# Expert slots in two levels, with early return gathers, and attention statistics in pairs

### What does this kernel compute?

```python
# x: (8, 512, 128) fp32
def ffn(x):                       # mixture of 8 experts, one per token
    xn  = rms_norm(x) * scale
    ids = argmin(dist2(xn, centroids))
    for e in range(8):
        a, g = split(xn @ up_w[e])            # 128 -> 512
        y = (a * silu(g)) @ down_w[e]         # 256 -> 128
        out = where(ids == e, y, out)
    return out + x

def attention(x):                 # linear recurrence along the 512 tokens of a batch
    r, k, v = split(x @ W_rkv + b); r = sigmoid(r); k = exp(k)
    u1, u2 = scan(lam, k * v), scan(lam, k)   # y[t] = lam * y[t-1] + u[t]
    return (u1 + gamma * k * v) / (u2 + gamma * k + 1e-6) * r @ W_o + b_o

x = x + 0.5 * ffn(layernorm(x))
x = x + attention(layernorm(x))
x = x + 0.5 * ffn(layernorm(x))
```

### Which lines change?

Slots are dealt in two levels. Every expert first gets the tiles that its tokens of batches 0-3 need; then every expert gets the tiles that its other tokens still need. The number of tiles stays 39, and tokens of batches 0-3 lie in the first 23 of them. The return gathers of batches 0-3 wait for the first 8 stores and follow the last row gather; those of batches 4-7 wait for all 13. The ring of gathered rows has 14 places instead of 6. The constants of attention are made on DVE between the tiles of the expert stage, one piece a tile. The x1 arguments and rows are made for two batches at a time, one iteration earlier.

```diff
@@ -45,8 +45,8 @@
 
 ROUND = 1.5 * 2.0 ** 23
 
-GATHER_BUFS = 6
-X1_GROUPS = ((0, 1), (1, 2), (2, 3), (3, 4), (4, 6), (6, 8))
+GATHER_BUFS = 14
+X1_GROUPS = ((0, 2), (2, 4), (4, 6), (6, 8))
 XT_BUFS = 3
 HT_BUFS = 4
 DOWN_LAG = 4
@@ -57,6 +57,10 @@
 OUT_GROUPS = SLOT_TILES // OUT_GROUP
 X_GROUPS = 4
 X_TILES = TILES // X_GROUPS
+EARLY = B // 2
+EARLY_TILES = EARLY * BT
+EARLY_SLOTS = EARLY_TILES + E - 1
+EARLY_STORES = -(-EARLY_SLOTS // OUT_GROUP)
 ROW_GROUPS = 2
 ROW_TILES = TILES // ROW_GROUPS
 ROW_BATCHES = B // ROW_GROUPS
@@ -216,9 +220,11 @@
         csum = sb("csum", [P, E, TILES])
         slot = sb("slot", [P, E, TILES])
         up_flat = up_raw[:, :, :].rearrange("p e h -> p (e h)")
-        tile_start = sb("tile_start", [P, E])
-        tiles_f = sb("tiles_f", [P, E])
-        tile_end = sb("tile_end", [P, E])
+        tile_start = sb("tile_start", [P, 2, E])
+        tiles_f = sb("tiles_f", [P, 2, E])
+        tile_end = sb("tile_end", [P, 2, E])
+        late_step = sb("late_step", [P, E])
+        late_slot = sb("late_slot", [P, E, TILES - EARLY_TILES])
         pos = sb("pos", [P, TILES])
         hi_f = sb("hi_f", [P, TILES])
         pos_i = sb("pos_i", [P, TILES], I32)
@@ -226,7 +232,7 @@
         lo = sb("lo", [P, TILES], BF16)
         src_sum = sb("src_sum", [P, SLOT_TILES])
         src_tok = sb("src_tok", [P, SLOT_TILES], I32)
-        past = sb("past", [1, SLOT_TILES, E])
+        past = sb("past", [1, SLOT_TILES, 2 * E])
         exp_f = sb("exp_f", [1, SLOT_TILES])
         exp_i = sb("exp_i", [1, SLOT_TILES], I32)
 
@@ -504,9 +510,9 @@
                     pool.indirect_dma_start(slot_dram, bass.IndirectOffsetOnAxis(ap=pos2[:, t:t + 1], axis=0),
                                             rows_out[:, t, :], None).then_inc(scattered[g], 16)
 
-            def gather_y(t):
-
-                pool.indirect_dma_start(x1[:, t, :], None, y_dram,
+            def gather_y(t, stores):
+
+                pool.indirect_dma_start(x1[:, t, :], None, y_dram[0:OUT_GROUP * P * stores, :],
                                         bass.IndirectOffsetOnAxis(ap=pos_i[:, t:t + 1], axis=0)
                                         ).then_inc(y_gathered[t // BT], 16)
 
@@ -527,14 +533,17 @@
                 gather_x(j)
             pool.memset(rows_out[:, :, TOKEN + 1:ROW_W], 0.0).then_inc(tokens_filled, 1)
             pool.iota(rows_out[:, :, TOKEN:TOKEN + 1].bitcast(I32), [[P, TILES]], base=0, channel_multiplier=1).then_inc(tokens_filled, 1)
-            for s in range(OUT_RING):
-                pool.wait_ge(y_stored[s], 16 * sum(1 for g in range(OUT_GROUPS) if g % OUT_RING == s))
-            def gather_tiles(t0, t1):
-
-                for t in range(t0, t1):
-                    gather_y(t)
-
-            gather_tiles(0, B * BT)
+            def stores_landed(n):
+
+                for s in range(OUT_RING):
+                    pool.wait_ge(y_stored[s], 16 * len(range(s, n, OUT_RING)))
+
+            stores_landed(EARLY_STORES)
+            for t in range(EARLY_TILES):
+                gather_y(t, EARLY_STORES)
+            stores_landed(OUT_GROUPS)
+            for t in range(EARLY_TILES, TILES):
+                gather_y(t, OUT_GROUPS)
             pool.wait_ge(tokens_filled, 2)
             for b in range(GROUPS2[-2][0]):
                 scatter_rows(b)
@@ -754,8 +763,8 @@
             for i in range(B + 3):
                 if 1 <= i <= B:
                     keys(i - 1)
-                if i <= 4:
-                    seed_x1(i)
+                if i in (0, 1, 3, 5):
+                    seed_x1((i + 1) // 2)
                 if i < B:
                     normalise(i)
                 if 1 <= i <= B:
@@ -764,8 +773,6 @@
                     xa_copy(i)
                 if i in (5, 7, 9):
                     seed_x2((i - 5) // 2)
-                if i == 5:
-                    seed_x1(5)
                 if 6 <= i:
                     normalise_ffn(i - 6)
                 if i == B + 2:
@@ -964,17 +971,29 @@
 
                 step.after(step.mark(v.tensor_tensor_scan(csum2, within[:, :, :].rearrange("p e t -> p (e t)"), total, 0.0,
                                                           ALU.mult, ALU.add)))
-                counted = step.mark(v.tensor_scalar(tiles_f[:, :], csum[:, :, TILES - 1], (P - 1) / 2, 1.0 / P,
-                                                    ALU.add, ALU.mult))
-                step.mark(v.tensor_tensor(slot2, csum2, rank_ps[:, 0:TILES * E], ALU.add))
-
+                counted = step.mark(v.tensor_scalar(tiles_f[:, :, :], csum[:, :, EARLY_TILES - 1::TILES - EARLY_TILES].rearrange("p e l -> p l e"),
+                                                    (P - 1) / 2, 1.0 / P, ALU.add, ALU.mult))
+                ranked = step.mark(v.tensor_tensor(slot2, csum2, rank_ps[:, 0:TILES * E], ALU.add))
+
+                late = slice(EARLY_TILES, TILES)
+                wide = [P, E, TILES - EARLY_TILES]
                 step.after(counted)
-                step.after(step.mark(v.tensor_scalar(tiles_f[:, :], tiles_f[:, :], ROUND, ROUND, ALU.add, ALU.subtract)))
-                step.after(step.mark(v.tensor_tensor_scan(tile_end[:, :], ones_f[:, 0:E], tiles_f[:, :], 0.0,
+                rounded = step.mark(v.tensor_scalar(tiles_f[:, :, :], tiles_f[:, :, :], ROUND, ROUND, ALU.add, ALU.subtract))
+                step.after(rounded)
+                is_late = step.mark(v.scalar_tensor_tensor(late_slot[:, :, :], tiles_f[:, 0, :].unsqueeze(2).to_broadcast(wide), float(P),
+                                                           slot[:, :, late], ALU.mult, ALU.is_le))
+                step.after(step.mark(v.tensor_tensor(tiles_f[:, 1, :], tiles_f[:, 1, :], tiles_f[:, 0, :], ALU.subtract)))
+                step.after(step.mark(v.tensor_tensor_scan(tile_end[:, :, :].rearrange("p l e -> p (l e)"), ones_f[:, 0:2 * E],
+                                                          tiles_f[:, :, :].rearrange("p l e -> p (l e)"), 0.0,
                                                           ALU.mult, ALU.add)))
-                step.after(step.mark(v.tensor_tensor(tile_start[:, :], tile_end[:, :], tiles_f[:, :], ALU.subtract)))
-                step.after(step.mark(v.scalar_tensor_tensor(slot[:, :, :], tile_start[:, :].unsqueeze(2).to_broadcast([P, E, TILES]),
-                                                            float(P), slot[:, :, :], ALU.mult, ALU.add)))
+                started = step.mark(v.tensor_tensor(tile_start[:, :, :], tile_end[:, :, :], tiles_f[:, :, :], ALU.subtract))
+                step.after(started)
+                step.mark(v.scalar_tensor_tensor(slot[:, :, :], tile_start[:, 0, :].unsqueeze(2).to_broadcast([P, E, TILES]),
+                                                 float(P), slot[:, :, :], ALU.mult, ALU.add))
+                step.after(step.mark(v.tensor_tensor(late_step[:, :], tile_start[:, 1, :], tile_end[:, 0, :], ALU.subtract)))
+                step.after(step.mark(v.scalar_tensor_tensor(late_slot[:, :, :], late_slot[:, :, :], float(P),
+                                                            late_step[:, :].unsqueeze(2).to_broadcast(wide), ALU.mult, ALU.mult)))
+                step.after(step.mark(v.tensor_tensor(slot[:, :, late], slot[:, :, late], late_slot[:, :, :], ALU.add)))
                 step.after(step.mark(v.tensor_tensor(slot2, slot2, onehot[:, :, :].rearrange("p e t -> p (e t)"), ALU.mult)))
                 step.after(step.mark(v.tensor_reduce(pos[:, :], slot[:, :, :].rearrange(by_token), axis=AX.X, op=ALU.add)))
 
@@ -998,8 +1017,8 @@
                                     ALU.is_equal).then_inc(in_slot_ready, 1)
 
                 counted = step.mark(v.tensor_tensor(
-                    past[:, :, :], iota_tile[0:1, :, 0:E],
-                    tile_end[0:1, :].unsqueeze(1).to_broadcast([1, SLOT_TILES, E]), ALU.is_ge))
+                    past[:, :, :], iota_tile[0:1, :, 0:2 * E],
+                    tile_end[0:1, :, :].rearrange("p l e -> p (l e)").unsqueeze(1).to_broadcast([1, SLOT_TILES, 2 * E]), ALU.is_ge))
                 if f == 0:
                     up_low(2)
                     up_low(3)
@@ -1010,6 +1029,7 @@
                 v.tensor_scalar(src_tok[:, :], src_sum[:, :], -1.0, 0.0, ALU.add, ALU.max).then_inc(route_ready, 1)
                 step.after(counted)
                 step.after(step.mark(v.tensor_reduce(exp_f[:, :], past[:, :, :], axis=AX.X, op=ALU.add)))
+                step.after(step.mark(v.scalar_tensor_tensor(exp_f[:, :], past[:, :, E - 1], -float(E), exp_f[:, :], ALU.mult, ALU.add)))
                 v.tensor_scalar(exp_i[:, :], exp_f[:, :], float(E - 1), None, ALU.min).then_inc(experts_ready, 1)
 
             def experts(f):
@@ -1053,6 +1073,8 @@
                         x_lo(j + 2)
                     if f == 0 and j >= DOWN_LAG:
                         y_moments(j - DOWN_LAG)
+                    if f == 0:
+                        attention_constants(j)
 
             def set_up():
```

(64 more changed lines are left out.)

### What does the profiler show before the change?

How to read it: one execution, slowest core, us unless ns; L and a number is a source line. 1 busy time by engine, 2 the same in 40 slices (tenths; PEclk the granted TensorE clock), 3 DMA queues, 4 the chain that set the end, 5 groups by cost and what they waited for, 6 DMA issues and landing times. The chain is left out here.

```text
span 309.5 us, 5714 instructions
## 1 busy us (share of the span) xinstructions
PE 252.8 (82%) x1349; PEld 186.5 (60%) x1349; DVE 197.3 (64%) x710; ACT 193.3 (62%) x503; POOL 153.9 (50%) x181
## 2 busy tenths in 40 slices
PE   3994078999999942675993999999975799999991
PEld 2994064877989730232442565565652589999991
DVE  4986873767777671154663489789995756556651
ACT  2469305878888730555544548757466488888880
POOL 7350027665666207777720000543646676666666
PEclk9999999999999995877998999999997589999998
DMA  6999202345335512222210000100115444521100
GB/s 188 265 321 176 51 3 58 71 73 98 87 82 96 71 57 53 53 53 46 53 28 0 0 2 1 38 32 19 48 40 146 115 143 130 142 71 45 42 27 11
DMA packets 27879, 23.49 MB, mean 76 GB/s; under 512 B 4538, under 2 KB 24137, under 8 KB 27848
## 3 DMA queue, kind: packets, MB, share of 16 engines
q1 hardware_dynamic: 23304, 13.86, 17.9%
q0 software_dynamic: 4544, 9.26, 13.1%
HBM read 13.18 MB, written 10.38 MB: 76 GB/s over the span
## 5 line engine op out<-in xcount | busy, mean ns | idle before, releaser
L504 POOL DMA_INDIRECT slot_scratch<-rows_mem,pos x32 | 32.7, 1020 | 61.7 <-DVE pos L913 47.8
L1028 DVE TENSOR_TENSOR hid<-up_ps,silu 128x256 f32<-128x256 f32 x78 | 33.1, 424 | 39.7 <-ACT silu L607 39.7
L493 POOL DMA_INDIRECT gathered<-xn_scratch,src_tok x39 | 37.0, 949 | 42.8 <-DVE src_tok L1010 22.7
L1429 PEld LDWEIGHTS y_ps<-down_half,ht 128*128 128x128 f32 x312 | 45.5, 190 | 8.5 <-issue 2.9
L1429 PE MATMUL y_ps<-down_half,ht 128*128 x312 | 48.1, 277 | 0.3
L517 POOL DMA_INDIRECT out<-rows_mem,x_xn x36 | 35.4, 982 | 17.2 <-issue 14.8
L599 ACT ACTIVATE xt_hi<-tr,cols 128x128 fp32r<-128x128 f32 x78 | 28.6, 367 | 24.0 <-PE tr L1393 23.8
L509 POOL DMA_INDIRECT x_xn<-y_scratch,pos_i x32 | 32.3, 1008 | 22.7 <-DMA y_scratch<-y_out 13.2
L1402 PE MATMUL up_ps<-up_hi,xt_hi 128*128 x78 | 38.9, 499 | 3.6 <-DVE xt_lo L1019 3.6
L607 ACT ACTIVATE silu<-up_ps 128x256 f32<-128x256 f32 x78 | 29.9, 384 | 6.4 <-PE up_ps L1404 6.4
L1019 DVE SCALAR_TENSOR_TENSOR xt_lo<-tr,cols,xt_hi 128x128 fp32r<-128x128 f32 x78 | 27.1, 349 | 9.1 <-ACT xt_hi L599 9.0
(11 more groups left out here) (245 smaller groups left out, 541.7 us busy)
## 6 DMA issues: line engine op xcount, KB each, us to landing
x_xn<-slot_scratch SPq DMA_DIRECT2D x39, 72.0 KB, 2.0
y_scratch<-y_out SPq DMA_DIRECT2D x13, 201.0 KB, 3.4
xn_scratch<-rows_mem SPq DMA_DIRECT2D x8, 260.0 KB, 7.6
x_xn<-in_L_attn_inputs SPq DMA_DIRECT2D x8, 256.0 KB, 4.4
up_raw<-in_L_ffn_up_w SPq DMA_DIRECT2D x1, 2048.0 KB, 9.2
slot_scratch<-empty_row SPq DMA_DIRECT2D x9, 72.0 KB, 7.7
gathered<-xn_scratch,src_tok POOLq DMA_INDIRECT x39, 2.8
out<-rows_mem,x_xn POOLq DMA_INDIRECT x36
```

The source lines that it names most:

```text
L493: pool.indirect_dma_start(gathered[:, j % GATHER_BUFS, :], None, xn_dram, bass.IndirectOffsetOnAxis(ap=src_tok[:, j:j + 1], axis=0)).then_ ...
L504: pool.indirect_dma_start(slot_dram, bass.IndirectOffsetOnAxis(ap=pos2[:, t:t + 1], axis=0), rows_out[:, t, :], None).then_inc(scattered[g ...
L1028: v.tensor_tensor(hid[:, n % HID_BUFS, :], up_ps[n % 2][:, 0:HID], silu[:, n % 2, :], ALU.mult).then_inc(hid_ready, 1)
L1429: last = mm(y_ps[n % 2][:, 0:D], ht[:, n % HT_BUFS, c * P:(c + 1) * P], down_half[:, at], start=c == 0, stop=c == 1)
```

### How fast was the old version?

| what | value |
|---|---|
| median of 3 runs | 311.23 us (308.56 to 313.69) |
| span of the profiled execution | 309.5 us |
| PE busy | 252.8 us (82%) |
| DVE busy | 197.3 us (64%) |
| ACT busy | 193.3 us (62%) |
| POOL busy | 153.9 us (50%) |

### What did the forecast say?

The prediction took the idle seam before attention, where return gathers are awaited, and TensorE's waits for normalised rows as the cost: 311.2 - 9.4 - 1.0 - 7.3 + 1.5 = 295.0 us, between 288 and 302.

### Faster or slower?

Change in run time: -7.2%.

The change takes the time from 310.79 us to 288.76 us (median of four runs, 288.49 to 289.84). The ratio is 0.9285, with a 95% interval of 0.925 to 0.932. The profiled execution after has a span of 286.8 us, against 309.5 us before. The forecast was 295.0 us, between 288 and 302, so the result lies inside the range, 0.8 us above its lower end.

The account below looks back on a forecast made before the run.

Parts of the forecast that it names:

- the seam between the stages: Between first expert stage and attention: early gathers let DVE reach the x1 statistics at 112.3 instead of 121.70, 9.4 us less.
- the warm-up matmuls: Twelve half-clock matmuls between x1 statistics and first attention transpose: without the 10 us idle before them, about 1 us less.
- the order of the statistics: Early attention: x1 arguments in pairs, one iteration ahead, remove TensorE waits of 3.12 and 5.29 us; 7.3 of 8.4 counted.
- the longer routing: Routing: some five more dependent DVE operations and wider counts for the expert list, which releases TensorE; 1.5 us more.
- The 16 early gathers: End of first expert stage: gathers of batches 0-3 (20 us) fit beside the last 15 expert tiles on GpSimd.
- Batches 4 and 5: Attention: batches 4-7 are gathered from 115.4 us on, so these two are there near 128, before their iteration.
- The ring: First expert stage: the deeper ring lets GpSimd's row gathers run ahead, giving room for early gathers; no separate gain counted.
- The strongest way to the other side: Seam: early gathers late, first pair waits for eight gathers, 5 us more, plus 1.5 routing: about 318 us; slower given 0.02.

### Why the forecast of 295 us was right, and 6 us too high

The measured cause has two parts. First, the return gathers of the first four batches run, for the most part, inside the first expert stage, so attention starts when the stage ends: with that alone undone the kernel took 305.17 us against 288.76, 16.4 us more. Second, the x1 statistics are made in pairs of batches, one iteration before they are needed: with that alone undone it took 299.21 us, 10.4 us more. These are not parts of one sum with the total of 22 us, since the pieces need each other. A pair of batches wants eight gathers, which is costly only when they are late. The early gathers need the deeper ring of gathered rows: with 6 places instead of 14 it took 293.85 us, 5.1 us more.

The forecast was a sum: the seam between the stages, the warm-up matmuls, the order of the statistics, and the longer routing. Point by point:

- **The seam would lose 9.4 us of waiting for gathers, and the warm-up matmuls in it about 1 us.** Right in size, and for the 9.4 us in mechanism. From the end of the last measured tile to the first attention transpose the kernel needed 14.31 us before and 3.92 us after, 10.39 us less: DVE begins the x1 statistics 9.49 us earlier against that mark, and the step from there to the transpose fell from 4.90 to 4.00 us. This last 0.9 us is not simply faster warm-ups. Before, they took 4.95 us at half clock and the transpose followed at once; after, they run beside the end of the stage (from 110.11, 2.75 us), and the transpose waits 1.98 us for ACT's normalised rows. That DVE's attention constants no longer stand between the last tile and the statistics is part of it: with them put back there the first transpose came 3.12 us later, but the whole kernel took only about 1.1 us more, compared at the same mean clock.
- **The 16 early gathers would fit beside the last 15 expert tiles.** This step was wrong. Twelve of them had started when the stage ended at 110.93 us; the last started at 115.88 us. The first gather came at 97.14 us, because it stands behind the 39 row gathers (the last at 93.56) and behind the eighth store, on which GpSimd then waited another 2.00 us. Only the first pair of batches was there in time; DVE waited 5.44 us for the second. The forecast survived because attention needs one pair to start; nothing in it had counted on that. The wait for the second pair did cost something: with the constants put back, DVE waited 2.08 us instead of 5.44 and the 3.12 us by which attention started late had become 1.07 us at the second expert stage, so about 2 us of the wait lay on the path.
- **Batches 4 and 5 would be there near 128 us, before their iteration.** Nearly. The late gathers follow the early ones, so they began at 117.13 us and not at 115.4, and the last of the pair's eight started at 125.86 us. Such a gather landed 2.4 to 3.2 us after its issue, and DVE read the third pair at 130.09 us without a wait. That leaves 1 to 2 us.
- **The order of the statistics, 7.3 us.** Right in mechanism, 1.7 us too small. The two waits of TensorE for normalised rows fell from 3.12 and 5.29 us to 0.60 and 0.29 us, 7.5 us together, and the stretch from the first transpose to the second expert stage shrank by 9.03 us (113.90 to 104.87). With the old order and early gathers it took 114.42 us, and with the new order and late gathers 107.08 us, so this gain belongs to the order. The forecast had counted the waits alone. In that stretch TensorE's idle time fell by 7.7 us (18.4 to 10.7), about the waits, and its busy time for the same matmuls by 1.3 us (95.51 to 94.21): the four transposes behind the longer wait, for instance, took 1.12 us before and 0.66 after.
- **Routing, 1.5 us more.** Right: the first up product comes 1.70 us later.
- **Left out of the sum: the expert stage.** It is 3.06 us shorter (63.10 to 60.04). The ring was seen only as what lets GpSimd run ahead. But TensorE had waited 7.0 us in this stage for gathered rows, and after the change 1.3 us. In the kernel before, the deeper ring alone took 1.5 us off the program (309.47 against 310.94). In its profiled execution the first three tiles ran at half clock; from the eighth up product on the stage took 50.76 us there, against 53.93 before and 50.51 after. So the ring accounts for nearly all of this gain. Why the kernel with the change and a ring of 6 needs 51.99 us for the same part, and not 53.9, stays open.
- **Left out of the sum: the second expert stage.** Nothing changed in it, and it took 67.08 us instead of 69.00. Its first products ran at half clock for two tiles, where before it was four and part of a fifth. Nothing that the change does is known to bring this 1.9 us; as far as the runs show it is luck of the profiled execution.
- **The strongest way to the other side, 318 us: the early gathers are late, and the first pair waits for eight gathers instead of four.** Its condition was tried nearly as stated: with no return gather before the end of the stage and pairs of batches, the time was 305.17 us, still below before. The wait did come (14.15 us for the first pair; the seam grew by 3.8 us, to 18.12), but that estimate had dropped the gain from the order, 6.8 us here (113.90 to 107.08), and did not know of those in the two expert stages, 3.6 and 1.9 us.

The sum had the change at 16.2 us, and the two profiled executions differ by 22.7 (the medians by 22.0). Of the 6.5 us between, the order explains 1.7, the expert stage 3.1 and the second stage 1.9; routing gives 0.2 back.

### What carries over to other kernels?

When a stage ends with a store and the next begins with a gather of what was stored, deal the work so that what the next stage needs first is finished first: here a few small operations in the routing (1.70 us) made it possible to run the gathers early and so to shorten the seam by 10.39 us. Look at whatever shares the queue of the transfers moved forward, since they start no earlier than the last transfer ahead of them: here a ring of 14 places instead of 6 let the last row gather start at 93.56 us instead of 100.07, and the first early gather at 97.14 instead of 101.77. In a software pipeline, make small per-batch statistics an iteration before their use, even in larger groups (the runs changed both together); the larger group costs something only at the start, and only if its data come late (in the kernel before with nothing but the pairs, attention started 3.3 us later, and the whole still took 4.4 us less).

### What did the runs show of the hardware?

GpSimd's issue of indirect DMAs has a nearly steady pitch. A gather of 128 rows occupies it for 0.94 us and the next begins 0.30 us later, for row gathers and return gathers alike. In the kernel after this holds for 30 of the 32 return gathers; two took 1.31 and 1.68 us (before, four took 1.10 to 1.89 us), and no run shows why. The 32 take 40 us, and a return gather lands 2.5 us (median) after its issue, a row gather 3.3 us. The Trainium skill, "DMA: Bandwidth & Descriptors", section "SWDGE vs HWDGE vs iDMA", gives irregular transfers to GpSimd. The trace agrees: all 32 return gathers are issued by POOL, and no other engine takes a share of the 40 us.

The second expert stage has two lengths, with the same work and instructions. The first up products (only their rows of the PE timeline) of the kernel after

```profile
219.72 0.79 PE L1416 MATMUL up_ps<-up_hi,xt_hi 128*128 x1 [1.54 <-DVE xt_lo L1039]
221.23 0.78 PE L1416 MATMUL up_ps<-up_hi,xt_hi 128*128 x1
224.16 0.49 PE L1416 MATMUL up_ps<-up_hi,xt_hi 128*128 x1 [1.19 <-DVE xt_lo L1039]
```

and of the same kernel with DVE's attention constants made behind the first expert stage

```profile
220.79 0.79 PE L1415 MATMUL up_ps<-up_hi,xt_hi 128*128 x1 [1.52 <-DVE xt_lo L1039]
222.29 0.78 PE L1415 MATMUL up_ps<-up_hi,xt_hi 128*128 x1
225.26 0.79 PE L1415 MATMUL up_ps<-up_hi,xt_hi 128*128 x1 [1.12 <-DVE xt_lo L1039]
227.19 0.78 PE L1415 MATMUL up_ps<-up_hi,xt_hi 128*128 x1
229.11 0.78 PE L1415 MATMUL up_ps<-up_hi,xt_hi 128*128 x1
```

differ in when the clock rises: after two tiles in the first, after five in the second (0.79 us is the product at 1.2 GHz, 0.48 us at 2.4 GHz), with nearly the same waits ahead. The stage then takes 67.08 us or 69.01 us. Other kernels of this study fell on either side: 67.11 us for the changed kernel with late gathers and 67.28 with a ring of 6, but 68.98 us with the old order, and 68.92 and 69.17 us for the kernel before with the pairs alone and with the ring alone. The four executions of the kernel with the constants behind the stage suggest that it goes by the execution and not by the kernel: they took 289.67, 289.75, 291.49 and 291.67 us, the first two at a mean granted clock of 0.966, the others at 0.955 and 0.956. The four of the kernel after are not sorted by their clock in this way (288.92 us at 0.955, 289.84 at 0.962), and only one execution of each kernel has a timeline. So a distance of 1.9 us between two profiled executions may be nothing but this. The Trainium skill, "TensorE: Matmul & The Clock Gate", section "What's actually happening", says that the throttled state is the default and that activity releases it. The trace of before agrees: between 116 and 120 us, without a single matmul, the granted clock is 0.51. From 121.81 us the warm-up matmuls run; the clock is 0.50 until 124 us, 0.71 from there to 128 us, and 1.00 behind that. What decides between two and five tiles was not tried.
